# A fused attention and quantized feed-forward kernel: weights loaded by another queue, first attention turns interleaved with the last chunk, masks added on TensorE, rounding taken off GpSimd

## What was changed

The two down-projection weights are loaded as float32 by SyncE ahead of the x pieces and cast by ScalarE and VectorE; before, GpSimd's queue loaded and cast them, and the third x piece waited for them. The first bound covers five tiles and is made a round earlier. The first eight attention pairs (tile 0) are written between the last steps of chunks 6 and 7, in other PSUM banks, and their sums and normalizations come later. The squares of chunks 6 and 7 go from ScalarE to GpSimd. The causal mask is added to the scores by a small matmul on TensorE (116 in all, one for each diagonal block). Feed-forward pieces 0 to 3 enter the stream between the last summed pieces and are converted two tiles earlier, and from piece 7 on the ring has five buffers. In the up product, VectorE reads the product's bank beside ScalarE's relu and takes the maximum from the bank. The rounding of the hidden rows is done by VectorE (first half) and ScalarE (second half) by adding 128 and subtracting it after the transposition; GpSimd has no part in it. Reloads of the last four residuals go from SyncE's queue to ScalarE's.

```diff
-UNIT_AT = {20 + 4 * u: u for u in range(64)}
+UNIT_AT = {24 + 4 * u: u for u in range(64)}
...
-STREAM += [("ws", k) for k in range(48, 64)] + [("wf", k) for k in range(NPC)]
+for k in range(48, 64):
+    STREAM.append(("ws", k))
+    if k in (53, 56, 59, 62):
+        STREAM.append(("wf", (k - 53) // 3))
+STREAM += [("wf", k) for k in range(4, NPC)]
+N3 = STREAM.index(("wf", 7))
...
+    else:
+        _s = ([5, 6] + _last3)[(_p - N3) % 5]
...
-        FEW = 6
+        FEW, EARLY = 5, 8
...
+        def slot_bank(n):
+            return 2 if n < 4 else 4 + n % 2
...
+                s.dma_start(out=wdkvf[:], in_=wdkv_t).then_inc(wdkv_landed, 16)
+                s.dma_start(out=wdqf[:], in_=wdq_t).then_inc(wdq_landed, 16)
                 for item in STREAM[:N5]:
-                    if item == ("x", 2):
-                        s.wait_ge(wts, NWTS)
                     piece(item)
...
-                s.wait_ge(pe4_, c("pe", "up", 7, 7))
-                for t in range(4):
-                    s.wait_ge(spilled[t], 16)
-                    s.dma_start(out=y2[4 + t][:], in_=x1_dram[t * P:(t + 1) * P, :]).then_inc(res_landed[t], 16)
...
-                p.dma_start(out=wdkvb[:], in_=wdkv_t).then_inc(wts, 16)
-                p.dma_start(out=wdqb[:], in_=wdq_t).then_inc(wts, 16)
...
+                def ksquare(r):
...
+                    k_ = Kf[:, r * D:(r + 1) * D]
+                    p.tensor_tensor(ksq[:], k_, k_, op=ALU.mult).then_inc(pool1, 1)
...
+                ksquare(6)
...
+                qsquare(6)
+                ksquare(7)
+                qsquare(7)
...
-                    for n in {5: (0, 1), 6: (2,), 7: (3,)}.get(t, ()):
+                    for n in {2: (0,), 3: (1,), 4: (2,), 5: (3,)}.get(t, ()):
                         clip(n)
...
-                def hround(q):
-                    for half in range(2):
-                        p.wait_ge(dve4_, c("dve", "hint", q, half))
-                        p.tensor_scalar(hb[q][:, half * D:(half + 1) * D], ints[half][:], 127.0, -127.0,
-                                        op0=ALU.min, op1=ALU.max).then_inc(pool4_, 1)
...
-                        i = e.matmul(ps[:, at0 + o_:at0 + o_ + w], Kf[:, ko:ko + P], rhs, start=True, stop=True)
+                        i = e.matmul(ps[:, at0 + o_:at0 + o_ + w], Kf[:, ko:ko + P], rhs, start=True, stop=not p_.diag)
+                        if p_.diag:
...
+                            i = e.matmul(ap3(ps, at0 + o_, [[4096, P], [w // 4, 4], [1, 32]]), iden[:],
+                                         ap3(maskb, 0, [[32, P], [0, 4], [1, 32]]), start=False, stop=True)
...
+                uq(6)
+                bound(0)
+                scores(0)
+                turn(7)
+                values(0)
+                qturn(6)
+                scores(1)
+                knorm(6)
+                scores(2)
+                knope(7)
+                qnorm(5)
+                values(1)
+                uq(7)
+                scores(3)
+                values(2)
+                scores(4)
+                qturn(7)
+                values(3)
+                scores(5)
+                values(4)
+                knorm(7)
...
-                xturn(6)
                 for q in range(OWN):
-                    if q == 4:
+                    up(0, q)
+                    if q == 0:
+                        xturn(6)
+                    if q == 3:
                         xturn(7)
...
-                def mask(k):
-                    v.wait_ge(act2, c("act2", "exp", k))
...
-                    done(v.tensor_tensor(cols, rl[k % 2][:], rl[k % 2][:], op=ALU.mult), "h", ic, q)
-                    own()
-                    done(v.tensor_reduce(hm[:, q * 8 + ic:q * 8 + ic + 1], cols, axis=AX.X, op=ALU.max))
+                    done(v.tensor_reduce(hm[:, q * 8 + ic:q * 8 + ic + 1], bank(q), axis=AX.X, op=ALU.max))
+                    done(v.tensor_tensor(cols, bank(q), rl[k % 2][:], op=ALU.mult), "h", ic, q)
...
+                    done(v.tensor_scalar(hb[q][:, 0:D], hb[q][:, 0:D], sc[:, 24 + q:25 + q], 128.0, op0=ALU.mult, op1=ALU.add),
+                         "hround", q)
...
+                a.wait_ge(wdq_landed, 16)
+                done1(a.activation(wdqb[:], wdqf[:], AF.Copy), "wdq")
...
+                def hround(q):
+
+                    a.wait_ge(dve4_, c("dve", "hscale", q))
+                    done(a.activation(hb[q][:, D:IFF], hb[q][:, D:IFF], AF.Relu, scale=sc[:, 24 + q:25 + q], bias=up128[:]),
+                         "hround", q)
...
+                def reload(t):
+
+                    a.wait_ge(pe4_, c("pe", "up", 7, 2 * t + 1))
+                    a.wait_ge(spilled[t], 16)
+                    a.dma_start(out=y2[4 + t][:], in_=x1_dram[t * P:(t + 1) * P, :]).then_inc(res_landed[t], 16)
...
-    mask = (kp[:, None] <= 4 * np.arange(32)[None, :] + cc).astype(np.float32)
+    mask = np.where(kp[:, None] <= 4 * np.arange(32)[None, :] + cc, 0.0, -1e6)
```

More of the change, by code:

```diff
@@ L98 @@
 N5 = len(STREAM)
-STREAM += [("ws", k) for k in range(48, 64)] + [("wf", k) for k in range(NPC)]
+for k in range(48, 64):
[4 more added lines that the diff above has]
+N3 = STREAM.index(("wf", 7))
 SLOT, LAND, PRIOR = {}, {}, {}
-_uses, _user = [0] * 5, [None] * 5
+_uses, _user = [0] * 7, [None] * 7
+_last3 = [(p - N5) % 3 for p in range(N3 - 3, N3)]
 for _p, _it in enumerate(STREAM):
-    _s = _p % 5 if _p < N5 else (_p - N5) % 3
+    if _p < N5:
+        _s = _p % 5
+    elif _p < N3:
+        _s = (_p - N5) % 3
+    else:
+        _s = ([5, 6] + _last3)[(_p - N3) % 5]
     SLOT[_it], PRIOR[_it] = _s, _user[_s]
@@ L176, in _write @@
         ring += [at(f"ring{i + 3}", D, F32, R_Y + 8192 * i) for i in range(2)]
+        ring += [at(f"ring{i + 5}", D, F32, R_I + 8192 * i) for i in range(2)]
         ringi = [r.bitcast(I32) for r in ring]
@@ L215, in _write, with ob_of, dg_of @@
         dg = [at(f"dg{i}", 512, BF16, R_S + 2048 + 1024 * i) for i in range(2)]
+        ObE = [at(f"obe{i}", 512, BF16, R_W + 59808 + 1024 * i) for i in range(4)]
+        dgE = at("dge", 512, BF16, R_W + 55296)
+        def ob_of(n):
+            return ObE[n] if n < 4 else Ob[n % 2]
+        def dg_of(n):
+            return dgE if n < 4 else dg[n % 2]
         hb = [at(f"hb{q}", IFF, BF16, R_W + 8192 * q) for q in range(OWN)]
@@ L277, in _write, with norm_bank @@
         pe4_, dve4_, act4_, pool4_ = sem("ffn_pe"), sem("ffn_dve"), sem("ffn_act"), sem("ffn_pool")
-        NCONST, NWTS = 10 * 16, 2 * 16
-        FEW = 6
+        NCONST, NLATE = 7 * 16, 3 * 16
+        FEW, EARLY = 5, 8
         BOUNDS = ((0, FEW), (FEW, OWN))
         BOUND_BANK = (1, 6)
-        NORM_BANK = {("k", r): 7 if r < 7 else 3 for r in range(NCH)}
-        NORM_BANK.update({("q", r): {5: 0, 6: 3, 7: 6}.get(r, 4) for r in range(NCH)})
-        assert all(PAIRS[k].width <= 512 for k in range(1, 11, 2)), "bank 3 is free up to pair 11"
+        NORM_BANK = {("q", r): 6 if r == 7 else 4 for r in range(NCH)}
+        assert LAST_OF[3] == EARLY - 1 and all(PAIRS[k].width <= 512 for k in range(1, EARLY, 2))
+        def slot_bank(n):
+            return 2 if n < 4 else 4 + n % 2
+        def norm_bank(n):
+            return 6 if n < 4 else 7
+        SUMS_AT, SPREAD_AT = {}, {}
+        for n_ in range(32):
+            k_ = LAST_OF[n_] + 2 if n_ >= 4 else EARLY + 3 * n_
+            SUMS_AT.setdefault(k_, []).append(n_)
+            SPREAD_AT.setdefault(k_ + 2, []).append(n_)
         def order(oc):
@@ L342, in _ @@
                 residual(1)
-                for k in (48, 49):
-                    piece(("ws", k))
+                for item in STREAM[N5:N5 + 2]:
+                    piece(item)
                 s.wait_ge(pe2, c("pe2", "pv", len(PAIRS) - 1))
@@ L348, in _ @@
                 residual(3)
-                for k in range(50, 54):
-                    piece(("ws", k))
+                for item in STREAM[N5 + 2:N5 + 6]:
+                    piece(item)
                 residual(4)
                 residual(5)
[L353 to L365, removed]
-                s.wait_ge(pe4_, c("pe", "up", 7, 7))
-                for t in range(4):
-                    s.wait_ge(spilled[t], 16)
-                    s.dma_start(out=y2[4 + t][:], in_=x1_dram[t * P:(t + 1) * P, :]).then_inc(res_landed[t], 16)
-                for k in range(39, NPC):
-                    piece(("wf", k))
+                for item in STREAM[N5 + 6:]:
+                    if item == ("wf", 7):
+                        s.wait_ge(pool3, c("pool3", "xq", 6))
+                    elif item == ("wf", 8):
+                        s.wait_ge(pool3, c("pool3", "xq", 7))
+                    piece(item)
                 for t in range(OWN):
@@ L596, in values @@
                     e.wait_ge(act2, c("act2", "exp", k))
-                    if p_.diag:
-                        e.wait_ge(dve2, c("dve2", "mask", k))
-                    if p_.first and p_.n >= 2:
+                    if p_.first and p_.n >= 6:
```

(106 more changed lines are left out.)

272 lines of the change are left out of this document (128 added, 144 removed), and 3 rows, old and new, of the table wint_after.

## The program it belongs to

```python
# x is (2, 4096, 2048); 16 heads, 4 key/value heads, head size 128 (queries 96 + 32 rotated, keys 64 + 64 rotated), values 256
cq = t5_layer_norm(x @ w_dq, gamma_q)                  # 2048 -> 128
q_nope, q_rope = split(cq @ w_uq)                      # 128 -> 16 * 128
ckv, k_rope = split(x @ w_dkv)                         # 2048 -> 128 + 64
kv = t5_layer_norm(ckv, gamma_kv) @ w_ukv              # 128 -> 4 * (64 + 256)
scores = where(causal, -inf, q @ k.T / sqrt(128))
out = (softmax(scores) @ v) @ w_o                      # 16 * 256 -> 2048
x = layernorm(x + out)
# feed-forward; the activations are rounded to 8 bits by row, the weights to -1, 0, 1 by their mean size
h = square(relu(bitlinear(x, w_up)))                   # 2048 -> 4096
x = layernorm(x + bitlinear(h, w_down))                # 4096 -> 2048
```

## Where the time went without the edit

| What | Value |
|---|---|
| measured time, median of 3 | 1188.87 us (1188.81 to 1189.38) |
| the profiled execution's own time | 1188.71 us |
| span shown by the profile, slowest core | 1187.0 us |
| spans of the eight cores | 1178.7 to 1187.0 us |
| PE busy, VectorE, ScalarE, GpSimd | 85%, 63%, 39%, 28% |
| mean granted TensorE clock of the slowest core | 0.942 |
| mean of one TensorE weight load | 98 to 104 ns |

### Profiler output for the unedited kernel

How to read it: one execution, slowest core, us unless ns; L and a number is a source line. 1 busy time by engine, 2 the same in 40 slices (tenths; PEclk the granted TensorE clock), 3 DMA queues, 4 the chain that set the end, 5 groups by cost and what they waited for, 6 DMA issues and landing times.

```text
span 1187.0 us, 17357 instructions; the slowest of 8 cores (1178.7 to 1187.0 us)
## 1 busy us (share of the span) xinstructions
PE 1006.7 (85%) x5344; PEld 477.8 (40%) x5344; DVE 742.2 (63%) x1108; ACT 462.5 (39%) x525; POOL 328.1 (28%) x191
## 2 busy tenths in 40 slices
PE   1688776798999999989995979999957399999996
PEld 1466532333333333334442424444423154444442
DVE  0477756877776677627787287777795245351544
ACT  0165574778898998944420121212211021000000
POOL 2777302111111212001133132223275231433200
PEclk9899877999999999999998989999987699999998
DMA  8999801578698988657664154443440701644333
GB/s 210 337 336 333 287 1 36 198 272 307 235 300 300 318 283 299 256 178 249 247 214 176 62 187 142 161 159 143 149 170 20 263 1 72 213 147 166 148 133 152
DMA packets 34357, 233.22 MB, mean 196 GB/s; under 512 B 4576, under 2 KB 4960, under 8 KB 6496
## 3 DMA queue, kind: packets, MB, share of 16 engines
q1 hardware_dynamic: 30528, 222.31, 53.7%
q10 hardware_dynamic: 3456, 8.50, 2.0%
q0 software_dynamic: 288, 1.31, 0.7%
HBM read 220.83 MB, written 12.58 MB: 197 GB/s over the span
## 4 chain that ended last, share of the span: by engine, by line
PE 65%; DVE 9%; DMA 9%; issue 7%; ACT 6%; POOL 2%; SPq 1%; DVEq 0%; ACTq 0%; POOLq 0%
PE ps L739 35%; PE ps L590 9%; PE ps L606 7%; PE ps L684 7%; DMA ring<-x_pc 5%; ACT e L1275 4%; PE ps L621 2%; DMA wdqb<-wdq_t 2%; DVE ring L1038 2%; DMA ring<-w_pc 1%; DVE hb L1102 1%; PE ps L729 1%; DVE e L948 1%; POOL xT L390 1%; DMA ring<-wo_pc 1%
## 5 line engine op out<-in xcount | busy, mean ns | idle before, releaser
L1275 ACT ACTIVATE e<-ps,negB 128x1024 bf16<-128x1024 f32 (+2 forms) x288 | 287.7, 1042 | 52.8 <-PE ps L590 50.6
L739 PE MATMUL ps<-wq,xqT 128*128 128x512 bf16 x1024 | 231.6, 390 | 19.6 <-POOL wq L413 19.6
L739 PE MATMUL ps<-wq,hb 128*128 128x512 bf16 x1024 | 224.3, 381 | 2.6 <-POOL wq L413 2.6
L413 POOL TENSOR_SCALAR wq<-ring 128x2048 bf16<-128x2048 int32 x64 | 127.5, 2001 | 284.7 <-DVE ring L1038 199.0
L590 PE MATMUL ps<-q,kf 128*128 128x512 bf16 (+1 forms) x576 | 165.2, 369 | 17.6 <-ACT e L1275 13.7
L606 PE MATMUL ps<-e,zt 128*128 128x512 bf16 (+1 forms) x576 | 165.7, 370 | 13.3 <-DVE e L948 12.2
L739 PEld LDWEIGHTS ps<-wq,xqT 128*128 128x128 bf16 x1024 | 101.9, 100 | 147.2 <-issue 33.5
L739 PEld LDWEIGHTS ps<-wq,hb 128*128 128x128 bf16 x1024 | 100.3, 98 | 123.8 <-issue 6.0
L402 POOL CAST wob<-ring 128x2048 bf16<-128x2048 f32 x32 | 61.1, 1912 | 267.0 <-DMA ring<-wo_pc 156.1
L1324 ACT ACTIVATE rl<-ps,srow 128x512 f32<-128x512 f32 x64 | 43.9, 687 | 215.8 <-PE ps L739 91.4
L684 PE MATMUL ps<-wp,q 128*128 128x512 bf16 x512 | 113.1, 382 | 0.0
(11 more groups left out here) (132 smaller groups left out, 999.2 us busy)
## 6 DMA issues: line engine op xcount, KB each, us to landing
ring<-w_pc SPq DMA_DIRECT2D x128, 1024.0 KB, 6.5
ring<-x_pc SPq DMA_DIRECT2D x32, 1024.0 KB, 13.9
ring<-wo_pc SPq DMA_DIRECT2D x32, 1024.0 KB, 9.5
out_own<-y SPq DMA_DIRECT2D x8, 1024.0 KB, 3.9
y<-x_own SPq DMA_DIRECT2D x4, 1024.0 KB, 7.4
yt<-x_own SPq DMA_DIRECT2D x4, 1024.0 KB, 9.0
x_dram<-yt ACTq DMA_DIRECT2D x4, 1024.0 KB, 4.5
y<-x_dram SPq DMA_DIRECT2D x4, 1024.0 KB, 10.9
```

The lines of the kernel that those rows point to most:

```text
L413: p.tensor_scalar(wq[n % 8][:], ringi[SLOT[("wf", n)]][:], 1.0, -1.0, op0=ALU.min, op1=ALU.max).then_inc(pool4_, 1)
L739: i = e.matmul(bank(q), act_of(k), wq[n % 8][:, k % 4 * 512:(k % 4 + 1) * 512], start=start and k == 0, stop=stop and k == 15)
L1275: a.activation(E[k % 3][:, 0:p_.width], ps[:, at0:at0 + p_.width], AF.Exp, scale=CSC, bias=negB[:, p_.n:p_.n + 1]).then_inc(act2, 1)
```

## Forecast, written ahead of the run

TensorE was taken to bound the kernel over long stretches, but to stand still or run at a low clock in four places. Terms: 1188.9 - 8 - 10 + 2 - 20 - 25 = 1128 us; range 1110 to 1150.

## Timing with the edit

The kernel now needs 6.6% less time.

The changed kernel takes 1111.18 us (median; 1109.84 to 1112.96) against 1189.12 us before on the same chip, a ratio of 0.9345 with a 95% interval of 0.9328 to 0.9361: 78 us faster. The forecast was 1128 us, with a range of 1110 to 1150. Times are medians of all runs of a kernel; the ratios leave out the few runs in which one die (four of the cores) ran at a lower granted clock, so a gain by the ratio can differ by 1 or 2 us from a difference of medians. One count ahead of the prediction has to be mended: the trace has 128 mask matmuls, not 116.

A forecast was written before the change was run, and what follows sets the result against it.

The forecast's parts named there:

- Up to down: Between up and down products: GpSimd's rounding goes, reloads leave the weight pieces' queue; 57 us window, about 19 us work, 25 us gained.
- Masks: In attention: TensorE's 12.2 us wait for masks goes, 116 small matmuls cost 12 us; with the join's leftovers 2 us lost.
- Join: Between 146 and 175 us: interleaving the first pairs and moving four squares off ScalarE gives back about 10 us.
- Start: First 30 us of transfers: weights loaded first by SyncE bring 211 GB/s to the later 336 GB/s; 8 us gained.
- Output to up: Output to up product: the 22.2 us wait for converted weight pieces mostly falls away; 18 us plus 2 us of clock gained.

## Review

### Why the prediction was right, and where its terms were not

The main cause of the 78 us is the passage from the up product to the down product. From the first to the last transposition of the hidden rows TensorE took 114.1 us before and 73.8 us after (core 1). Put into the kernel before, the new rounding alone (VectorE and ScalarE instead of GpSimd) gave 22 us over the whole and brought this stretch to 89.4 us; with the new squares (one operand read from the product's PSUM bank) it was 29 us in all; with the four residual reloads also moved out of the queue of the weight pieces it was 40 us (ratio 0.9663, interval 0.9613 to 0.9712), and the stretch took 75.9 us. The second cause is the masks on TensorE: alone they gave 19 us (ratio 0.9847).

**Total.** 1128 us were forecast and 1111.18 us measured: 61 us of gain forecast, 78 us measured. The direction and the place of most of the gain were right. The range of 1110 to 1150 holds the result by only 1.2 us, and that is partly luck. On core 1 the passage from up to down gave 15 us more than forecast, attention with its join 9 us more, and the down product, for which nothing was forecast, 4 us; the start gave 7 us less and the way from the output product to the up product 5 us less.

**Up to down, forecast 25 us.** The forecast took a window of 57 us, counted 19 us of work at full clock and 13 us of idle time left to VectorE's chain, and called the rest gained. The mechanism was right in the main and the term mis-sized: 40.3 us. The 57 us held the worst of the dip, while the transpositions run over 114 us with waits at both ends of it; all of TensorE's waits before transpositions were 42.0 us on core 1. Of the idle time 7.1 us stayed, not 13. Inside the term, the rounding took the stretch down by 25 us and the reloads by 14 us. These shares hold for this order; the reloads were not moved alone.

Two waits make 32 of the 42.0 us, and neither is put down to GpSimd. The first, 13.9 us, is for VectorE's copy of the first transposed rows. While TensorE stood, VectorE did two squares of 2.4 us each and four passes of 1.3 us that made int32 values for GpSimd to round; with the new rounding it needs one pass of 0.75 us for each tile, the squares here take 0.7 us, and the longest such wait is 3.7 us (10.5 us with the new squares and the old rounding). In the trace before, no engine's wait is put down to GpSimd's rounding itself: it took VectorE's time. The second wait, 18.2 us, is put down to ScalarE's copy, but the chain goes back through VectorE, which waited 12.5 us for a weight piece, to four 1 MB reloads ahead of the piece in SyncE's queue. With rounding and squares changed and the reloads left, 11.0 us of it remained, the piece taking 16.4 us to land; with the reloads moved it was gone. The forecast named the reloads but gave them no price of their own.

**Squares.** The 64 squares of the up product read two float32 operands from SBUF before. On core 1:

```profile
L1102 DVE TENSOR_TENSOR hb<-rl x64: 679/1138/2376, 675.6 to 960.9; 128x512 bf16<-128x512 f32 x64
L1156 DVE TENSOR_TENSOR hb<-ps,rl x64: 675/680/684, 636.4 to 886.7; 128x512 bf16<-128x512 f32 x64
```

The slow ones are those that meet GpSimd. Of the 512 squares of the eight cores before, the 216 beside which no GpSimd instruction of over 0.5 us ran took 679 to 694 ns, and the 296 that overlapped one took 1811 ns in the median and up to 2379. One on core 1 starts 0.27 us after a conversion of a weight piece, takes 2.16 us and ends 0.54 us behind the conversion. With one operand from PSUM, 3072 squares in six kernels took 671 to 695 ns, with GpSimd at work or not. The Trainium skill, page "SBUF — State Buffer", section "SBUF: two separate sides", says that a VectorE operation with two SBUF inputs and a GpSimd operation that reads SBUF take turns on a shared port pair, each for a whole instruction. The traces agree, with these numbers. The squares alone were worth 7.6 us: about 5 us up to the first transposition (241.0 to 236.2 us from the last output matmul, mean of the eight cores) and 3 us in the stretch of the transpositions (112.6 to 109.4 us). The forecast had no term for them.

**Masks, forecast 2 us lost.** This step failed. It balanced TensorE's wait for masks (12.2 us) against 116 matmuls at the 0.1 us of a weight load. There are 128, and in the trace of the changed kernel the matmul behind one begins 0.056 us (median) after it, so they cost about 7 us. The multiplications had also stood ahead of other work on VectorE: with the masks on TensorE alone, TensorE's wait for VectorE's normalizations at the join fell from 7.4 to 3.9 us, and the granted clock rose from 0.82 to 0.91 at the join and from 0.98 to 1.00 in the long stretch behind it. The attention stage came out 19.8 us shorter on core 1 with this part alone, and 17.4 us in the mean of the eight cores. How much of that is the clock's and how much the waits' was not separated.

**Join, forecast 10 us from the interleaving and the moved squares.** 9.1 us were gained on core 1 up to the first weight sum, so the number was met, but by luck: the reason given was wrong. The masks alone gave 8.8 us of it. The whole change without the interleaving (and without the moved squares of keys and queries) took 1117.49 us, a ratio of 0.9363 with an interval (0.9336 to 0.9391) that holds the whole change's 0.9345; 10 us would be a ratio of about 0.943. The whole attention stage took 356.9 us without it and 354.1 us with it, in the mean of the eight cores, so it is worth some 3 us. TensorE's idle time at the join went into other waits: after the change it waits there 3.0 us for keys, 2.9 us for the bound and 2.4 us for GpSimd's square.

**Start, forecast 8 us.** This step failed: 1.3 us were gained. The forecast read 211 GB/s over the first 30 us, against 336 GB/s behind them, as idle capacity. But the DMA engines' share was 0.89 in the same row. The two weights were cast on the way, and the trace counts them as written (768 and 512 KB), while loaded as float32 they are 1536 and 1024 KB. The windows up to TensorE's first projection, before and after (the last two numbers are the DMA share and GB/s):

```profile
0.00:22.80 22.80, 0.03 (x1) 0.06 (x2) 0.00 (x0) 0.00 (x0) 6.33 (x10) 1.00 0.87 196
0.00:21.90 21.90, 0.04 (x1) 0.08 (x2) 1.76 (x1) 3.19 (x2) 2.65 (x6) 1.00 0.86 256
```

Adding the 1.3 MB that the count leaves out to the 4.5 MB of the first gives 5.8 MB in 22.8 us, against 5.6 MB in 21.9 us after: the same stream at the same speed, in another order. The last x piece is converted from 132.2 us before and from 132.1 us after.

**Output to up, forecast 20 us.** The forecast was that a wait of 22.2 us for converted weight pieces mostly falls away. 20.6 us were gained from the last output matmul to the first transposition of the hidden rows, but 5.1 us were lost in the output stage ahead, and the 20.6 us are not the early pieces' alone. With only the early pieces taken back, a wait of 15.1 us for converted pieces came back and that part grew by 13.0 us; about 5 us of the rest are the new squares' (above). The output product, from first to last matmul, shrank from 122.3 to 115.8 us; in all 4.9 us were lost. The conversions had moved into a stretch where VectorE, busy 92.3 of 122.3 us, once came 3.7 us too late for TensorE. The forecast had not asked what they would delay.

**What stays open.** Rounding, squares and reloads (40 us), masks (18 us by the ratio), early pieces (5 us) and interleaving (2 to 3 us) make about 65 of the 78 us. About 13 us were not run by themselves: the five buffers, the new order of the transpositions of x and of the conversions, and the start. The down product from the last transposition on, for one, became 4.2 us shorter (187.1 to 182.9 us), and no run tells why. Whether these parts carry the rest, or the others give more when they stand together, was not tested.

### What to carry to other kernels

Cut the span where the last matmul of one kind and the first of the next begin, and take the whole stretch in which a wait occurs; the worst window inside it understated here what the change gave (25 us forecast, 40 us measured). A wait is put down to the engine that came last: follow it back along the chain before naming its cause. Here TensorE's longest wait before the transpositions stood under ScalarE's copy and was for a weight piece behind four reloads, and the rounding on GpSimd cost VectorE's time, for which TensorE waited. Read a difference of a few microseconds from all cores and not from one. Before calling a transfer stream slow, read the busy share of its engines beside its GB/s, above all where a cast makes the counted bytes smaller than the bytes read.

### What was not expected of the hardware

A 128-column matmul added into a bank that has just been written costs TensorE 0.056 us from start to start (median of 128), though its row says 0.22 us. 89 of them more in the long attention stretch came with less busy time, not more (259.7 us before, 257.95 us with them), but at a granted clock of 1.00 instead of 0.98, so a part of their cost is hidden in that. And a square of two SBUF operands varied between 679 and 2379 ns, by whether GpSimd worked beside it, while the same square with a PSUM operand stayed within 671 to 695 ns in all kernels that had it.
